# Adding the first mixture's expert results inside the projection, block by block

**Profile.** One profiled execution on the slowest core, in us unless ns is written; L12 is line 12 of the kernel. 1 busy time (PEld: TensorE's weight loads), 2 busy tenths in 40 slices (PEclk: granted clock), 3 DMA queues, 4 the chain that ended last, 5 costly groups with the idle time before them and its releaser, 6 DMA issues. The chain is left out here.

```text
span 4211.1 us, 89695 instructions
## 1 busy us (share of the span) xinstructions
PE 3097.8 (74%) x17107; PEld 2437.4 (58%) x17108; DVE 2577.0 (61%) x7656; ACT 1401.1 (33%) x3503; POOL 2394.1 (57%) x2405
## 2 busy tenths in 40 slices
PE   2667666777799975499458943999999999754882
PEld 1334444444577754499447843777777777543882
DVE  5333333333688887455567853777777777785555
ACT  1333333333455543366330001222222222221661
POOL 3777777777344535433207735777777777435441
PEclk6777777777899986699778975999999999955996
DMA  5333333333100003333425621333333333223446
GB/s 189 105 105 105 105 105 105 104 104 104 54 14 14 15 25 107 110 97 98 152 78 157 169 88 48 98 99 100 98 98 99 99 99 99 64 80 120 119 125 215
DMA packets 279155, 417.78 MB, mean 99 GB/s; under 512 B 93612, under 2 KB 193829, under 8 KB 278826
## 3 DMA queue, kind: packets, MB, share of 16 engines
q0 software_dynamic: 102240, 262.44, 21.8%
q1 hardware_dynamic: 154810, 114.43, 9.7%
q10 hardware_dynamic: 22032, 40.12, 3.0%
HBM read 335.07 MB, written 81.39 MB: 99 GB/s over the span
## 5 line engine op out<-in xcount | busy, mean ns | idle before, releaser
L463 POOL DMA_INDIRECT att_rows<-projected,att_picked x782 | 779.1, 996 | 304.3 <-issue 215.7
L568 PE MATMUL agg_part<-agg_rows,agg_hot 128*128 x1760 | 686.2, 532 | 318.0 <-ACT agg_rows L518 147.3
L463 POOL DMA_INDIRECT agg_rows<-normed,agg_picked x782 | 746.3, 954 | 282.7 <-issue 214.7
L568 PEld LDWEIGHTS agg_part<-agg_rows,agg_hot 128*128 128x128 f32 x1760 | 405.3, 255 | 598.4 <-issue 546.5
L518 ACT ACTIVATE agg_rows<-agg_rows,agg_group_weight 128x256 f32<-128x256 f32 x782 | 354.9, 501 | 668.7 <-DMA agg_rows<-normed,agg_picked 668.7
L540 DVE TENSOR_TENSOR sums<-sums,agg_part 128x257 f32 x440 | 186.7, 424 | 631.6 <-PE agg_part L568 630.1
L2381 PE MATMUL att_part<-att_weighted,att_hot 128*128 128x260 f32 x1760 | 495.6, 405 | 0.0
L1501 POOL DMA_INDIRECT results<-mix_experts_result,mix_experts_result_id x220 | 213.6, 971 | 373.8 <-DVE mix_experts_result L1593 340.0
L2329 DVE TENSOR_TENSOR att_weighted<-att_rows,att_weighted 128x512 f32<-128x512 f32 x440 | 307.7, 699 | 176.1 <-issue 176.1
L2364 PEld LDWEIGHTS att_ps_logit<-att_table,att_hot_turned 128*128 128x128 f32 x1760 | 242.3, 192 | 253.1 <-issue 251.7
L2385 PE MATMUL att_ps_warm<-att_warm,att_ident 128*128 128x512 f32 x880 | 365.9, 497 | 0.0
(11 more groups left out here) (369 smaller groups left out, 6435.0 us busy)
## 6 DMA issues: line engine op xcount, KB each, us to landing
maxima_spread<-look ACTq DMA_DIRECT2D x153, 256.0 KB
mix_experts_rows<-slots SPq DMA_DIRECT2D x110, 258.0 KB
mix_sum_got<-results SPq DMA_DIRECT2D x28, 896.0 KB
agg_rows<-normed,agg_picked POOLq DMA_INDIRECT x782
att_rows<-projected,att_picked POOLq DMA_INDIRECT x782
projected<-attention_sums SPq DMA_DIRECT2D x7, 910.0 KB
nodes<-x SPq DMA_DIRECT2D x7, 896.0 KB, 12.5
normed<-nodes SPq DMA_DIRECT2D x7, 896.0 KB, 5.6
```

Of the source, the lines that this page charges most:

```text
L463: pool.indirect_dma_start(rows[:, half * U + u, g, 0:width], None, source, bass.IndirectOffsetOnAxis(picks.picked[:, at, u * GE + g:u * GE ...
L568: last_mm = pe.matmul(part[u % 2][:, :], hot[:, u % HOT, g, :], rows[:, ds(place, 1), g, :].rearrange("p o d -> p (o d)"), start=(g == 0), ...
```

**Old kernel.**

| what | value |
| --- | --- |
| median of 3 runs | 4213.88 us (4210.85 to 4218.25) |
| the profiled execution: its own time, its span | 4212.84 us, 4211.1 us |
| VectorE (DVE) busy over the span | 2577.0 us, 61% |
| TensorE (PE) busy over the span | 3097.8 us, 74% |
| ScalarE (ACT) busy over the span | 1401.1 us, 33% |
| GpSimd (POOL) busy over the span | 2394.1 us, 57% |
| first mixture's sum: first load issued | 2069.89 us |
| projection: first statistics | 2117.69 us |
| projection: first normalized tile | 2141.74 us |
| maxima: first load issued | 2210.58 us |

**Computes.**

```python
x = x + gnn0(layernorm(x))                  # convolution over the edges
x = x + ffn0(layernorm(x))                  # 6 experts, the best 2 of each node
x = x + gnn1(layernorm(x))                  # graph attention, 4 heads of 64
x = x + ffn1(layernorm(x))                  # 8 experts, the best 2 of each node

# ffn0: the end of it
sel = take_along_axis(expert_out, top_i)
combined = sum(sel * routing_weights[..., None])
# gnn1: the beginning of it
h = (x @ W).reshape(N, H, C)                # x is the layer norm of the nodes
a_src = einsum('nhc,hc->nh', h, att_src)
a_dst = einsum('nhc,hc->nh', h, att_dst)
```

**Patch.** The stage of the first mixture's sum is gone. Its loads, additions and, per block, the statistics, aggregates and roots are now in the projection: those of block 0 ahead of the tiles, those of block b + 1 in between the pairs of block b. The weights are loaded ahead of the expert results and prepared ahead of the first addition. The loops over blocks are written out. The second mixture's sum stays a stage of its own. The shares of the two experts move from the mixture's tables to those of the whole program.

```diff
-        self.share = sb("share_all", [P, NT, 2])
+        self.share = sb("share", [P, NT, 2])            # in Arena
...
         @block.sync
         def _(sp):
+            def load(b):
+                if b >= 3:
+                    sp.wait_ge(both_added, (b - 2) * BT)
+                for c in range(2):
+                    sp.dma_start(got[:, b % 3, c, :, :], results[c][:, b * BT:(b + 1) * BT, :]
+                                 ).then_inc(got_in[b % 3], 16)
...
+            load(0)
+            load(1)
+            load(2)
...
-            blocks(sp, store)
+            for b in range(NB):
+                if b + 3 < NB:
+                    load(b + 3)
+                store(b)
...
         @block.scalar
-            act.wait_ge(var, 1)
-            act.activation(moments[:, :, 3], moments[:, :, 2], ACT.Sqrt).then_inc(scale, 1)
+            def root(b):
+                act.wait_ge(var, b + 1)
+                act.activation(moments[:, b * BT:(b + 1) * BT, 3], moments[:, b * BT:(b + 1) * BT, 2], ACT.Sqrt
+                               ).then_inc(scale, 1)
+
             act.wait_ge(w_complete, 1)
             act.activation(w_hi[:, :, :], w_raw[:, :, :], ACT.Copy).then_inc(w_hi_ready, 1)
+            root(0)
...
                     act.activation(f_hi[:, i, 0:n, :, :], turn[i][:, 0:n, :, :], ACT.Copy).then_inc(hi_ready, 1)
+                    if j == NPAIR - 1 and b + 1 < NB:
+                        root(b + 1)
                     if j:
                         copy_h(j - 1)
...
         @block.vector
-            for t in range(NT):
-                o.mark(dve.bn_stats(stats[:, t, :], a.nodes[:, t, :]))
-            o.wait_apart(settled)
-            for t in range(NT):
-                o.mark(dve.bn_aggr(moments[:, t, 0:2], stats[:, t, :]))
-            o.wait()
-            o.link(dve.tensor_scalar(moments[:, :, 2], moments[:, :, 1], EPS, None, ALU.add))
-            dve.reciprocal(moments[:, :, 2], moments[:, :, 2]).then_inc(var, 1)
+
+            def add(b, j):
+                if j == 0:
+                    dve.wait_ge(got_in[b % 3], 32 * (b // 3 + 1))
+                for c, ready in ((0, first_added), (1, both_added)):
+                    for k in PAIRS[j]:
+                        t = b * BT + k
+                        if c:
+                            dve.wait_ge(first_added, t + 1)
+                        x = a.nodes[:, t, :]
+                        dve.scalar_tensor_tensor(out=x, in0=got[:, b % 3, c, k, :], scalar=a.share[:, t, c:c + 1],
+                                                 in1=x, op0=ALU.mult, op1=ALU.add).then_inc(ready, 1)
+                dve.wait_ge(both_added, b * BT + PAIRS[j][-1] + 1)
+                for k in PAIRS[j]:
+                    o.mark(dve.bn_stats(stats[:, b * BT + k, :], a.nodes[:, b * BT + k, :]))
+
+            def measure(b):
+                o.wait_apart(settled)
+                for t in range(b * BT, (b + 1) * BT):
+                    o.mark(dve.bn_aggr(moments[:, t, 0:2], stats[:, t, :]))
+                o.wait()
+                inverse = moments[:, b * BT:(b + 1) * BT, 2]
+                o.link(dve.tensor_scalar(inverse, moments[:, b * BT:(b + 1) * BT, 1], EPS, None, ALU.add))
+                dve.reciprocal(inverse, inverse).then_inc(var, 1)
...
-            dve.wait_ge(scale, 1)
+            for j in range(NPAIR):
+                add(0, j)
+            measure(0)
...
+                dve.wait_ge(scale, b + 1)
                 norm(0)
                 norm(1)
                 for j, ts in enumerate(PAIRS):
...
                     if j + 2 < NPAIR:
                         norm(j + 2)
-
-            blocks(dve, tiles)
+                    if b + 1 < NB:
+                        if j < 2:
+                            add(b + 1, 2 * j)
+                            add(b + 1, 2 * j + 1)
+                        if j == 1:
+                            measure(b + 1)
+
+            for b in range(NB):
+                tiles(b)
...
-        mix(nc, a, "mix0", first_mixture(aps), aps)
+        mix(nc, a, "mix0", first_mixture(aps))         # no longer adds the results
```

More of the change, by code:

```diff
@@ L1270, in pick @@
                 own.mark(dve.tensor_copy(chosen[:, :, :], top_index[:, :, 0:2]))
-                share = r.share[:, b * BT:(b + 1) * BT, :]
+                share = a.share[:, b * BT:(b + 1) * BT, :]
                 if NEXP == 2:
@@ L1673, in _, with add_results @@
             turns(pe, one)
-def add_results(nc, a, r, name, out=None):
+def add_results(nc, a, name, out):
     with Stage(nc, f"{name}_sum") as st:
@@ L1692, in _ @@
                                  ).then_inc(got_in[b % 3], 16)
[L1693 to L1699, removed]
+            rows = out.rearrange("(t p) d -> p t d", p=P)
+            for b in range(NB):
+                sp.wait_ge(both_added, (b + 1) * BT)
+                sp.dma_start(rows[:, b * BT:(b + 1) * BT, :], a.nodes[:, b * BT:(b + 1) * BT, :]
+                             ).then_inc(stored, 16)
+            sp.wait_ge(stored, 16 * NB)
         @block.vector
@@ L1710, in _, with mix @@
                         dve.scalar_tensor_tensor(out=x, in0=got[:, b % 3, c, t - b * BT, :],
-                                                 scalar=r.share[:, t, c:c + 1], in1=x, op0=ALU.mult, op1=ALU.add
+                                                 scalar=a.share[:, t, c:c + 1], in1=x, op0=ALU.mult, op1=ALU.add
                                                  ).then_inc(ready, 1)
-def mix(nc, a, name, moe, w, out=None):
+def mix(nc, a, name, moe):
     with ExitStack() as stack:
@@ L1719, in mix @@
         run_experts(nc, a, r, name, moe)
-        add_results(nc, a, r, name, out)
 def project(nc, a, w):
@@ L1736, in project @@
         terms = st.sbuf("terms", [P, KD, 2, D])
+        got = st.sbuf("got", [P, 3, 2, BT, D])
         stats = st.sbuf("stats", [P, NT, 6])
@@ L1749, in project @@
         spare_cleared, stored = st.sem("spare_cleared"), st.sem("stored")
+        got_in = [st.sem(f"got_in{i}") for i in range(3)]
+        first_added, both_added = st.sem("first_added"), st.sem("both_added")
         block = st.stack.enter_context(nc.Block())
[L1751 to L1755, removed]
         @block.sync
         def _(sp):
+            rows = a.projected_dram.ap().rearrange("(t p) d -> p t d", p=P)
+            logits = a.logit_dram.ap().rearrange("(t p) d -> p t d", p=P)
+            results = a.results_dram.ap()[0:2 * NP, :].rearrange("(c t p) d -> c p t d", c=2, p=P)
+            def load(b):
[4 more added lines that the diff above has]
+                                 ).then_inc(got_in[b % 3], 16)
             sp.dma_start(w_raw[:, :, 0:D], w["L1_gnn_W"].rearrange("(k p) n -> p k n", p=P)).then_inc(weights_in, 16)
@@ L1761, in _ @@
                 sp.dma_start(att[:, i, :], w[name].to_broadcast([P, D])).then_inc(weights_in, 16)
-            rows = a.projected_dram.ap().rearrange("(t p) d -> p t d", p=P)
-            logits = a.logit_dram.ap().rearrange("(t p) d -> p t d", p=P)
+            load(0)
+            load(1)
+            load(2)
             def store(b):
@@ L1807, in tiles @@
                 copy_h(NPAIR - 1)
-            blocks(act, tiles)
+            for b in range(NB):
+                tiles(b)
         @block.vector
@@ L1839, in norm @@
                         dve.wait_ge(turned, b * NPAIR + j - 1)
[L1840 to L1843, removed]
+                    for k, i in enumerate(PAIRS[j]):
+                        t = b * BT + i
+                        last = dve.tensor_scalar(normed[:, j % 2, k, :], a.nodes[:, t, :], moments[:, t, 0:1],
+                                                 moments[:, t, 3:4], ALU.subtract, ALU.mult)
                     last.then_inc(normed_ready, 1)
+                dve.wait_ge(scale, b + 1)
                 norm(0)
@@ L1886, in tiles @@
                     mm.then_inc(h_ready, 1)
-            blocks(pe, tiles)
+            for b in range(NB):
+                tiles(b)
 def find_maxima(nc, a, src_of_edge, dst_of_edge):
@@ L2449, in program @@
             finish_attention(nc, a, aps)
-        mix(nc, a, "mix1", second_mixture(aps), aps, out=aps["out"])
+        mix(nc, a, "mix1", second_mixture(aps))
+        add_results(nc, a, "mix1", aps["out"])
 def lay_out(inputs):
```

**After the run.** Change in run time: +0.17%.

| | before | after |
| --- | --- | --- |
| median | 4214.80 us (4202.55 to 4218.25, 20 runs) | 4221.27 us (4217.37 to 4226.68, 20 runs) |
| ratio after to before | | 1.0017, 95% interval 1.001 to 1.0024 |
| profiled execution: time, span | 4212.84, 4211.1 us | 4220.90, 4219.1 us |
| the stretch: first load of the sum (before) or of the weights (after), to first load of the maxima | 140.69 us | 146.33 us |
| VectorE busy in it | 95.26 us | 99.32 us |

The kernel is 6.5 us slower by the medians, which is 0.17%. Of the 8.0 us between the two profiled spans 5.64 us lie in the stretch that the change touches. 3.4 us had gathered before it begins (2073.29 against 2069.89 us) and 1.0 us comes back behind it. Only the stretch is explained here.

The account below looks back on a forecast made before the run. VectorE was taken to set the pace. Tiles start at 20 us, six blocks take 100 us, the last 9: end at 129 instead of 133 us, 4 us saved, a little given back. Forecast 4210.5 us, range 4202 to 4220.

Parts of the forecast that it names:

- the band of 0.2%: Whole kernel: a change of time within 0.2%, chance 0.70; faster by more 0.20, slower 0.10.
- the weights' preparation that no longer stands ahead of the tiles: From the inverse's end to the first tile: 3.7 us that now fits into the wait for the first load.
- VectorE sets the pace in this stretch.: Where the change acts: VectorE adds expert results and measures every node tile, and only then do the projection's tiles begin.
- About 14 us of waits for later loads go.: In the old sum: 22.25 - 7.85 = 14.4 us of idle time, waiting for its later loads, disappears.
- Tiles start at 20 us.: Projection's start: adds start at 10 us; after block 0's additions, statistics and aggregates, tiles start at 20 instead of 71.8 us.
- A block costs VectorE 14.6 us.: Each of six blocks with additions: 4.8 + 9.8 = 14.6 us of VectorE's time.
- The 0.7 us a block for the finer order: Additions and statistics inside each block: the finer order costs some 0.7 us of waits per block, an estimate.
- Two us of idle time at a block's start, 16.6 us a block, 100 us for six.: Block start: last matmuls, transposes and copy pass before the next subtraction, about 2 us idle, added to 14.6 us.
- The last block takes 9 us.: Last block of the projection, without additions: 9 us, after which the tiles end at 129 us instead of 133.
- The strongest way to the other side: TensorE's clock falls to 0.68 or below: block-start chain 3.5 us, blocks 18.2 us, kernel near 4221 us; no separate chance.

**Why the prediction was wrong.**

The forecast was 4210.5 us, a gain of about 4 us and most likely no difference to speak of. Measured was a loss: 4221.27 us against 4214.80. That is 0.17%, inside the band of 0.2% that was held likeliest, but on the other side, and 1.3 us above the end of the range of 4202 to 4220 us. The stretch (from the sum's first load to the maxima's first load) was to shrink by 4 us and grew by 5.64. The step that failed is the idle time at a block's start, put at 2 us and measured at 3.2 to 4.3 us in the blocks behind the first; a start and a last block that were put too short add to it.

**The main cause.** The change lets VectorE add and measure the next block while the projection runs, in order to fill its waits there. The waits were not filled. Before, VectorE stood idle for 26.0 us ahead of its subtractions, and after for 25.2 us. All of the added work sits in the first half of a block, so the third and fourth pair's subtractions come at its very end. Their 18 matmuls, the next block's transposes and ScalarE's copy then pass with only 1.4 us of normalizations for VectorE to do, and it waits 3.2 to 4.3 us per block. Two runs show it. With the additions and statistics of one pair moved into that wait, and nothing else edited, the stretch took 135.15 us instead of 146.33. With the order as it was and spare matmuls that held TensorE's granted clock at 1.00, it took 136.48 us. In both, the stretch fell by what VectorE's waits fell by (11.1 and 9.9 us). With both edits it took 129.42 us, and the kernel was 0.12% faster than the one before (ratio 0.9988, 0.9979 to 0.9998).

**What turned no gain into a loss.** With the waits nearly unchanged, everything that was added counts in full: VectorE was busy for 99.32 us instead of 95.26, since the additions of a pair, their statistics and the aggregates of a block wait for one another in small pieces. The remaining 1.58 us is idle time: 0.8 us less in the waits, and some 2.4 us more in the gaps between these pieces (1.0 us ahead of the statistics, 1.0 us ahead of the aggregates, the rest ahead of the two small operations that follow). The start brought nothing: the weights' preparation that no longer stands ahead of the tiles (3.7 us) and the stage boundary that is gone (1.07 us) were paid back by a first addition 12.8 us behind the first load instead of 7.85. No run took this busy time away or moved the start; both are read from the two traces.

Point by point:

- *VectorE sets the pace in this stretch.* Right for the kernel after, and for the 71.8 us ahead of the tiles before. In the old blocks it did not: there TensorE was busy for 7.44 of 8.3 us and VectorE for 4.76. By moving its work under them the change made VectorE the pacemaker, with 13.67 us of work in each of six blocks.
- *About 14 us of waits for later loads go.* Wrong reading. The 22.25 us of idle time on the first addition's row were all ahead of it: VectorE's last operation of the stage before ended at 2055.5 us, and 2077.74 + 38.88 us is 2116.62 us, just 1.07 us before the statistics. The old sum ran without a gap, so there was nothing of that kind to win. The sum of the forecast did not use it, but it made the change look richer than it was.
- *Tiles start at 20 us.* They started at 22.82 us. The first addition came 12.8 us after the first load, not 10: 6.7 us until the weights had landed and 11.4 us from the first result load's issue, where it took 7.85 us before. The transfers ahead of it in the queue are the likely reason; it was not tried.
- *A block costs VectorE 14.6 us.* It was busy 13.7 us, and with the small gaps a block without its wait took 14.06 us: 84.3 us for six instead of 87.6. The 0.7 us a block for the finer order were right: a block's additions and statistics took 8.55 us where a seventh of the old groups took 7.85.
- *Two us of idle time at a block's start, 16.6 us a block, 100 us for six.* The place was right and the size was wrong: 1.3 us in the first block and 3.2 to 4.3 us in the five behind it, 19.0 us instead of 12. Six blocks took 103.4 us, because the 7 us too few here and the 3.3 us too many in the item above partly cancel. The 2 us belong to the full clock, and with the clock held there the wait was just that, 2.0 us.
- *The last block takes 9 us.* It took 12.55 us, 10.94 with the clock held. It starts with the same exposed chain, 3.63 us, and has no additions to hide anything with.
- *The strongest way to the other side: TensorE's clock falls, a block's start costs 3.5 us, 4221 us.* Its mechanism is what happened: granted clock 0.70 to 0.86, waits of 3.2 to 4.3 us. The forecast should have started from this mechanism. It kept an idle time of 2 us although TensorE was to be busy for less than half of a block, and the old kernel's first block, behind idle time, had already run at 0.68. (At the low clock TensorE came out busy for 10.23 us of a block's 17.35.) That its time was met so closely, 4221.27 us, is partly luck. Its blocks were put at 18.2 us and took 17.2, some 6 us less for six, and the late start and the long last block, which it did not have, cost 6.4 us.

The misses add up: 2.8 us at the start, 3.4 in the six blocks, 3.55 in the last, 9.75 in all. The tiles were to end 129 us behind the first load and ended at 138.75 us.

The Trainium skill, "TensorE: Matmul & The Clock Gate", section "HAM oscillation — how this bites in real kernels", describes bursts of matmuls between waits for loads, each of which starts at the half clock again. This trace agrees in part. In all five blocks between the first and the last the second pair's burst, behind 3.8 us of idle time, ran at 0.22 us a matmul, the low of the two levels (in two of them after a matmul or two that took less), and the first pair's, behind 0.56 to 0.98 us, at 0.12. But of the bursts at these blocks' ends, behind 2.3 to 2.6 us, two ran at 0.22 us from their first matmul, and three began at 0.12 and fell to 0.22 inside the burst, so a gap right ahead is not the whole of it.

**What to carry to other kernels.**

Work that is moved under a pipeline gains only what it takes out of that pipeline's waits, so put it where each wait stands, and compare the sum of the waits before and after: here 26.0 and 25.2 us. If the filling makes TensorE's stream of matmuls sparse, price the chain that remains exposed at the low clock: here 3.2 to 4.3 us, and 2.0 us at the full one. An idle time in the row of a group lies ahead of one of its instructions: see how far back it reaches before you count it as something to win.

**What the runs showed of the hardware.**

- TensorE changed between its two levels within each block of the kernel after: 1.2 GHz (0.22 us per matmul of 264 columns) in the second pair's burst behind an idle stretch of 3.8 us, 2.4 GHz (0.12 us) in the first pair's. It also fell from the higher to the lower inside a burst (at 2148.3 us, behind 2.60 us of idle time and ten matmuls at 0.12 us).
- Busy with spare matmuls TensorE kept a granted clock of 1.00 from the second block on, although 60 of them took about 7.5 us of each block (28 of them 3.5 us) and nobody read what they made. A block went from 17.6 us (mean of five) to 16.07. With the additions of one pair moved as well, the same spare matmuls held the real ones up by 1.1 us.
- VectorE's additions follow each other every 0.40 us (38.88 us for 98) though one lasts 0.48 us, so neighbours overlap. Where each piece waits for the one before, part of that overlap is lost: a block's additions and statistics took 8.55 us (2100.06 to 2104.79 and 2105.70 to 2109.52 us) against 7.85 us for a seventh of the two groups before (38.88 and 16.10 us).
